# Graph layer on one core: the output computed transposed, with blocks of V stationary and adj moving, and rstd applied after the product with W1

### What is the reference?

```python
def reference(x, adj, L0_gnn_x, L0_gnn_weight, L0_gnn_bias):
    h = jnp.maximum(_layernorm(x, axis=-1), 0.0)          # x: 4096 x 256
    support = jnp.concatenate((adj @ h, adj, L0_gnn_x), axis=1)
    return x + support @ L0_gnn_weight + L0_gnn_bias       # adj: 4096 x 4096, all float32
```

### What does the change do?

The sums are kept transposed: PSUM holds blocks of 128 output features by 512 output rows. A block of V (128 rows by 128 features, high or low) is stationary, and 512 columns of adj (high or low) move in every product. Each block is multiplied by three such products instead of a 512-column and a 256-column one. The output rows are done in 4 passes of 1024; a chunk still covers 256 rows of V but 1024 of output, so each load of adj is 1 MB, and the inputs L0_gnn_x are the first chunk of each pass. The split blocks have a ring of three. The normalisation subtracts only the mean before the transpose (now on VectorE); rstd multiplies the product with W1 as W2 is added. The residual comes in a transposed copy of x, and the bias is one value for each partition, so a bank is emptied by one instruction. W1 and W3 are loaded from ScalarE's queue. All loops are written out. The core of the diff:

```diff
-WARMUP = 9
+G = 512
+PASSES = N // (2 * G)
+RAW = 4
+HL = 3
+WARMUP = 14
...
+            load_x(0)
+            sp.dma_start(raw[:, 0, 0:HALF], xg[0, :, 0:HALF]).then_inc(xg_half_loaded, 16)
+            load_w2(0)
+            load_x(1)
+            sp.dma_start(raw[:, 0, HALF:], xg[0, :, HALF:]).then_inc(raw_loaded[0], 16)
+            load_chunk(1)
...
+            act.dma_start(w1raw[:], w1).then_inc(w1_loaded, 16)
+            act.dma_start(w3raw[:], w3).then_inc(w3_loaded, 16)
...
-                    last = nc.scalar.activation(xn[:, b, k, :], X[:, bass.ds(s * TPC + k, 1), :], ACT.Identity,
-                                                bias=nmr[:, b, k:k + 1], scale=rstd[:, b, k:k + 1])
+                    last = nc.vector.tensor_scalar(xc[:, b, k], X[:, s % XRING, k], mv[:, b, k, 0:1], None,
+                                                   ALU.subtract)
...
-                    nc.vector.tensor_tensor(vf[:, b], vP[b], w2s[:, slot], ALU.add).then_inc(vf_ready, 1)
+                    last = nc.vector.scalar_tensor_tensor(out=vf[:, b, k], in0=vP[b][:, k], scalar=rstd[:, b, k:k + 1],
+                                                          in1=w2s[:, s % XRING, k], op0=ALU.mult, op1=ALU.add)
...
-                nc.vector.tensor_tensor(o, acc[:, bass.ds(par * TPG + j, 1), 1, :], tile, ALU.add)\
-                    .then_inc(half_added, 1)
-                dve.wait_ge(half_added, e * TPG + j + 1)
-                nc.vector.tensor_tensor(o, acc[:, bass.ds(par * TPG + j, 1), 0, :], o, ALU.add)\
-                    .then_inc(evacuated, 1)
+                    nc.vector.scalar_tensor_tensor(out=res[:, p % 2, j], in0=acc[:, (p % 2) * 4 + j],
+                                                   scalar=bias_s[:, j % 2:j % 2 + 1], in1=res[:, p % 2, j],
+                                                   op0=ALU.add, op1=ALU.add).then_inc(evacuated, 1)
...
-                nc.tensor.matmul(acc[:, bank], high, v, start=first, stop=False)
-                return nc.tensor.matmul(acc[:, bank, 0, :], low, v[:, 0, :], start=False, stop=last)
+                nc.tensor.matmul(acc[:, bank], V[:, kh, i, 0, n], high, start=first, stop=False)
+                nc.tensor.matmul(acc[:, bank], V[:, kh, i, 1, n], high, start=False, stop=False)
+                return nc.tensor.matmul(acc[:, bank], V[:, kh, i, 0, n], low, start=False, stop=last)
...
+            transpose(0)
+            project(0)
+            pe.wait_ge(w3L_ready, 1)
+            sum_half(0, 0)
+            transpose(1)
+            project(1)
+            sum_half(0, 1)
```

More of the change, by code:

```diff
@@ L15, with build @@
 F = 256
[L16 to L24, removed]
+FH = F // P
+G = 512
+PAIRS = N // (2 * P)
+STEPS = PAIRS + 1
+PASSES = N // (2 * G)
+CHUNKS = PASSES * STEPS
+RAW = 4
+HL = 3
+XRING = 4
 EPS = 1e-5
-WARMUP = 9
-assert ITER == TPG
-def build(nc, x, adj, xg, w1, w2, w3, bias, out):
+WARMUP = 14
+HALF = 2
+A11, A21, A12, A22 = range(4)
+def build(nc, xn, xt, adj, xg, w1, w2, w3, bias, out):
     f32 = mybir.dt.float32
@@ L81, in build @@
[L81 to L91, removed]
@@ L92, in build @@
-        xg_loaded = sem("xg_loaded")
-        ident_zero, ident_ready = sem("ident_zero"), sem("ident_ready")
-        warmed = sem("warmed")
+        bn = sb("bn", [P, 2, 2, 6])
+        mv = sb("mv", [P, 2, 2, 2])
+        sd = sb("sd", [P, 2, 2])
+        r0 = sb("r0", [P, 2, 2])
+        nwt = sb("nwt", [P, 2, 4, 2])
+        rstd = sb("rstd", [P, 2, 2])
+        xc = sb("xc", [P, 2, 2, F])
+        hH = sb("hH", [P, 2, FH, 2 * P], f32r)
+        hL = sb("hL", [P, 2, FH, 2 * P], f32r)
+        vf = sb("vf", [P, 2, 2, F])
@@ new lines, in build @@
+        acc = ctx.enter_context(nc.psum_tensor("acc", [P, 8, G], f32))
+        hT = [acc[:, 4 + b, :].rearrange("p (f n) -> p f n", f=FH) for b in range(2)]
+        vP = [acc[:, 6 + b, :].rearrange("p (k f) -> p k f", k=2) for b in range(2)]
+        w1_loaded, w3_loaded, bias_loaded = sem("w1_loaded"), sem("w3_loaded"), sem("bias_loaded")
+        x_loaded = [sem(f"x_loaded{i}") for i in range(XRING)]
+        w2_loaded = [sem(f"w2_loaded{i}") for i in range(XRING)]
+        raw_loaded = [sem(f"raw_loaded{i}") for i in range(RAW)]
@@ L95, in build @@
+        xg_half_loaded = sem("xg_half_loaded")
+        res_loaded = [sem(f"res_loaded{i}") for i in range(2)]
+        ident_zero, ident_ready, warmed = sem("ident_zero"), sem("ident_ready"), sem("warmed")
+        eps_ready = sem("eps_ready")
         bn_ready, mv_ready = sem("bn_ready"), sem("mv_ready")
@@ L118, in later @@
[L118 to L144, removed]
@@ L147, in groups @@
[L147 to L151, removed]
+        vH_ready, vL_ready = sem("vH_ready"), sem("vL_ready")
+        w1H_ready, w1L_ready = sem("w1H_ready"), sem("w1L_ready")
+        w3H_ready, w3L_ready = sem("w3H_ready"), sem("w3L_ready")
+        aH_ready, aL_ready, summed = sem("aH_ready"), sem("aL_ready"), sem("summed")
+        evacuated = sem("evacuated")
@@ L153, in _, with pass_of, pair_of, raw_count @@
+        out_stored = [sem(f"out_stored{i}") for i in range(2)]
+        tail_stored = sem("tail_stored")
+        block = ctx.enter_context(nc.Block())
+        def pass_of(c):
+            return c // STEPS
+        def pair_of(c):
+            return PAIRS if c % STEPS == 0 else c % STEPS - 1
+        def raw_count(c):
+            return 16 * (c // RAW + 1)
         @block.sync
         def _(sp):
-            def load_adj(g, c, slot):
-                sp.dma_start(raw[:, slot], adj[g, c]).then_inc(adj_loaded[slot], 16)
@@ L170, in _ @@
[L170 to L198, removed]
@@ new lines, in _ @@
+            sp.dma_start(raw[:, 0, 0:HALF], xg[0, :, 0:HALF]).then_inc(xg_half_loaded, 16)
[3 more added lines that the diff above has]
+            load_chunk(1)
+            load_x(2)
+            load_w2(1)
+            load_chunk(2)
+            load_x(3)
+            load_w2(2)
+            load_chunk(3)
+            load_w2(3)
+            for s in range(XRING, PAIRS):
+                sp.wait_ge(xc_ready, s - XRING + 1)
+                load_x(s)
+                sp.wait_ge(vf_ready, s - XRING + 1)
+                load_w2(s)
+                sp.wait_ge(aL_ready, 2 * (s - RAW + 1))
+                load_chunk(s)
@@ L201, in _ @@
+            for c in range(PAIRS, CHUNKS):
+                sp.wait_ge(aL_ready, 2 * (c - RAW + 1))
+                load_chunk(c)
+            for j in range(4):
+                sp.wait_ge(evacuated, (PASSES - 1) * 4 + j + 1)
+                sp.dma_start(out[PASSES - 1, :, j], res[:, (PASSES - 1) % 2, j]).then_inc(tail_stored, 16)
+            sp.wait_ge(tail_stored, 16 * 4)
         @block.gpsimd
@@ L206, in _ @@
                                     pattern=[[-1, P]], channel_multiplier=1).then_inc(ident_ready, 1)
[L208 to L215, removed]
+            pool.dma_start(bias_s[:], bias).then_inc(bias_loaded, 16)
@@ L259, in _, with load_res @@
-            for j in range(TPG):
-                tile = X[:, (GROUPS - 1) * TPG + j, :]
-                nc.gpsimd.tensor_tensor(tile, tile, bias_all[:], ALU.add).then_inc(biased, 1)
-            pool.wait_ge(out_stored, 16 * (GROUPS - 1))
+                pool.wait_ge(newton, s * 5 + 5)
+                nc.gpsimd.tensor_tensor(rstd[:, b], cube, r15, ALU.add).then_inc(rstd_ready, 1)
+            def load_res(p):
+                pool.dma_start(res[:, p % 2], xt[p]).then_inc(res_loaded[p % 2], 16)
@@ new lines, in _ @@
+            for s in range(PAIRS):
+                invert_root(s)
+                if s == 4:
+                    load_res(0)
+                if s == 8:
+                    load_res(1)
+            for p in range(PASSES - 1):
+                pool.wait_ge(evacuated, 4 * (p + 1))
+                pool.dma_start(out[p], res[:, p % 2]).then_inc(out_stored[p % 2], 16)
+                if p + 2 < PASSES:
+                    pool.wait_ge(out_stored[p % 2], 16 * (p // 2 + 1))
+                    load_res(p + 2)
@@ L324, in deviation, with h_high, v_high @@
+            def h_high(s):
+                act.wait_ge(hT_ready, s + 1)
+                if s >= 2:
+                    act.wait_ge(vP_ready, s - 1)
+                nc.scalar.activation(hH[:, s % 2], hT[s % 2], ACT.Relu).then_inc(hH_ready, 1)
+            def v_high(s):
+                act.wait_ge(vf_ready, s + 1)
+                nc.scalar.activation(V[:, :, s, 0, :], vf[:, s % 2], ACT.Copy).then_inc(vH_ready, 1)
+            def deviation(s):
                 act.wait_ge(mv_ready, s + 1)
[L325 removed]
+                if s >= 2:
@@ L326, in deviation @@
                     act.wait_ge(r0_ready, s - 1)
-                nc.scalar.activation(sd[:, b], mv[:, b, :, 1], ACT.Sqrt, bias=eps[:]).then_inc(sd_ready, 1)
-            def group(g, par):
-                split_xg_high(g)
-                with act.Fori(0, ITER) as i:
-                    for u in range(RING):
-                        split_high(g * CHUNKS + i * RING + u, u)
```

(233 more changed lines are left out.)

332 lines of the change are left out of this document (73 added, 259 removed).

### What did one profiled run look like?

How to read it: one execution, slowest core, us unless ns; L and a number is a source line. 1 busy time by engine, 2 the same in 40 slices (tenths; PEclk the granted TensorE clock), 3 DMA queues, 4 the chain that set the end, 5 groups by cost and what they waited for, 6 DMA issues and landing times.

```text
span 432.6 us, 7813 instructions
## 1 busy us (share of the span) xinstructions
PE 422.4 (98%) x2468; PEld 370.1 (86%) x2468; DVE 240.7 (56%) x331; ACT 183.0 (42%) x220; POOL 72.2 (17%) x185
## 2 busy tenths in 40 slices
PE   5999999999999999999999999999999999999996
PEld 5889999988888888888888888888888888888885
DVE  3888888773456444544446355644556344645442
ACT  4767677453334233423344233423343233423320
POOL 2354453400004000220004000310004000400002
PEclk9899999999999999999999999999999999999999
DMA  7966656364576456664566356644477356645502
GB/s 267 372 216 248 221 201 237 99 197 167 177 235 239 150 188 200 238 199 146 194 217 236 135 190 223 242 165 158 182 240 239 139 181 223 234 149 194 181 13 98
DMA packets 25451, 84.69 MB, mean 196 GB/s; under 512 B 2912, under 2 KB 3552, under 8 KB 25440
## 3 DMA queue, kind: packets, MB, share of 16 engines
q1 hardware_dynamic: 23472, 77.74, 52.2%
q0 software_dynamic: 1968, 6.82, 4.3%
HBM read 80.35 MB, written 4.19 MB: 195 GB/s over the span
## 4 chain that ended last, share of the span: by engine, by line
PE 94%; DMA 1%; DVE 1%; issue 1%; POOL 1%; ACT 1%; SPq 0%; DVEq 0%; ACTq 0%; POOLq 0%
PE acc L454 58%; PE acc L455 29%; PE acc L508 2%; PE acc L485 2%; PE acc L509 2%; PE acc L510 2%; DMA w1raw<-w 1%; DVE outs L364 0%; ACT xn L318 0%; POOL rstd L229 0%; SPq L163 0%; DVE outs L367 0%; DVE bn L388 0%; ACT w1H L286 0%; POOL nwt L227 0%
## 5 line engine op out<-in xcount | busy, mean ns | idle before, releaser
L454 PE MATMUL acc<-V,aH 128*128 (+1 forms) x1024 | 364.3, 400 | 0.0
L455 PE MATMUL acc<-V,aL 128*128 (+1 forms) x1024 | 287.5, 281 | 0.0
L348 DVE TENSOR_TENSOR aL<-raw,aH 128x1024 fp32r<-128x1024 f32 x128 | 159.4, 1246 | 159.3 <-ACT aH L270 159.3
L454 PEld LDWEIGHTS acc<-V,aH 128*128 128x128 f32 x1024 | 192.4, 188 | 46.6
L270 ACT ACTIVATE aH<-raw 128x1024 fp32r<-128x1024 f32 x128 | 135.4, 1060 | 205.9 <-PE acc L455 205.9
L455 PEld LDWEIGHTS acc<-V,aL 128*128 128x128 f32 x1024 | 193.5, 189 | 0.0
L257 POOL DMA_DIRECT2D out<-outs x7 | 4.0, 565 | 305.2 <-DVE outs L367 305.2
L254 POOL TENSOR_TENSOR X<-X,bias_all 128x256 f32 x28 | 31.2, 1142 | 1.8 <-ACT xn L318 1.6
L454 PE MATMUL acc<-V,xgH 128*128 128x512 f32 x64 | 23.9, 410 | 0.0
L318 ACT ACTIVATE xn<-X,nmr,rstd 128x256 f32 (+1 forms) x32 | 17.4, 591 | 3.9 <-POOL nmr L231 3.5
L508 PE MATMUL acc<-w1H,hH 128*128 128x256 f32 x64 | 18.6, 290 | 0.0
(11 more groups left out here) (37 smaller groups left out, 162.3 us busy)
## 6 DMA issues: line engine op xcount, KB each, us to landing
raw<-adj SPq DMA_DIRECT2D x128, 512.0 KB, 3.3
xgraw<-xg SPq DMA_DIRECT2D x8, 512.0 KB, 4.5
w2s<-w SPq DMA_DIRECT2D x16, 256.0 KB, 2.6
out<-outs POOLq DMA_DIRECT2D x7, 512.0 KB, 4.5
X<-x POOLq DMA_DIRECT2D x12, 256.0 KB, 2.9
X<-x SPq DMA_DIRECT2D x4, 256.0 KB, 6.8
out<-outs SPq DMA_DIRECT2D x4, 128.0 KB, 1.9
w3raw<-w SPq DMA_DIRECT2D x1, 256.0 KB, 3.0
```

The costliest lines, as they stand in the source:

```text
L348: nc.vector.tensor_tensor(aL[:, slot], raw[:, slot], aH[:, slot].bitcast(f32), ALU.subtract)\
L454: nc.tensor.matmul(acc[:, bank], high, v, start=first, stop=False)
L455: return nc.tensor.matmul(acc[:, bank, 0, :], low, v[:, 0, :], start=False, stop=last)
```

### How fast was the old version?

| what | before |
|---|---|
| time, median of 3 runs (lowest to highest) | 433.6 us (432.65 to 434.7) |
| span of the profiled execution | 432.6 us |
| PE (TensorE matmul) busy | 422.4 us, 98% |
| PEld (TensorE weight load) busy | 370.1 us, 86% |
| DVE (VectorE) busy | 240.7 us, 56% |
| ACT (ScalarE) busy | 183.0 us, 42% |
| POOL (GpSimd) busy | 72.2 us, 17% |
| DMA | 84.69 MB, mean 196 GB/s |
| mean granted TensorE clock | 0.995 of full speed |

### Faster or slower?

New time over old: 0.967, so faster.

| what | before | after |
|---|---|---|
| time, median of 4 runs each (lowest to highest) | 433.75 us (432.65 to 434.7) | 419.59 us (418.52 to 420.35) |
| ratio to before, 95% interval | | 0.967 (0.965 to 0.970) |
| span of the profiled execution | 432.6 us | 418.6 us |
| PE instructions, busy | 2468, 422.4 us | 1916, 408.6 us |
| mean granted TensorE clock | 0.995 | 0.995 |

What follows compares the result with a forecast made beforehand. The prediction took TensorE to bound the kernel, busy for 422.4 of 432.6 us. From 433.6 us it took 0.6 (products), 1.5 (start) and 2.6 (end), giving 428.9 us, range 424.5 to 433.8 us.

Steps and rivals of the forecast that it cites:

- The products cost by their columns, so the wide products bring nearly nothing (383.5 us against 384.1 us): Large sums on TensorE: 1,632 products of 512 columns cost about the same as 1,088 pairs of 768; 0.6 us gained.
- The first transposes come some 4 us earlier, 1.5 us is kept: Kernel start: early W1 and mean-only transposes start some 4 us sooner; TensorE's waits for work behind them leave 1.5 us.
- One instruction a bank keeps 2.6 us at the end: Kernel end: VectorE's 3.5 us of emptying falls to about 0.6 us, the store takes 0.3 us longer; 2.6 us kept.
- Gaps of 10 ns from the written-out program, or whole 1 MB chunks, could make it slower: Strongest way to slower: start waits for chunks, matmul gaps; some 16 us less the gains, about 445 us; slower 0.11.

### Why was the prediction wrong?

**The main cause.** The change was faster because TensorE spends time on each product beyond its columns, and the change cuts the products of the large sums from 2,176 to 1,632. In the later passes three products of 512 columns take 680 ns (226.7 ns each); with the same operands but the third product cut in two halves, in the order 512, 256, 512, 256, 1,536 columns take 693.3 ns. That is 0.417 ns a column and 13.3 ns a product. By this, 544 fewer products are worth 7.3 us; putting them back as half-width products cost 6.6 us (426.19 against 419.59 us), and 8.2 us in the order 512, 512, 256, 256 (427.80 us).

**The second cause.** The alternating 512 and 256 columns of the kernel before ran in a slow rhythm: 353.3 ns a pair, where 320 ns of columns and twice 13.3 ns make 346.7 ns. Over its last 816 pairs that is 5.4 us. With the same products in the order 512, 512, 256, 256 the kernel before took 428.09 us, 5.2 us less than the 433.30 us measured beside it. Neither the operands' roles, nor the half of the PSUM bank, nor a repeated stationary block sets this: with adj still stationary, two of seven groups ran at 346.7 ns a pair and five at 353.3 ns once one or two small products stood ahead of each group; with the 256-column products sent into either half of the bank in turn nothing moved (433.81 us); with V stationary, the widths in turns and never the same block twice in a row the time stayed low (424.76 us). The fast and the slow groups ran the same products at the same clock and much the same DMA rate (197 and 200 GB/s). So what decides lies outside a group's products; that it is the moment at which the stream starts fits, but no run set that moment by itself. The stream of equal 512-column products reached its 680 ns in every later pass, also behind small products.

The account from the two profiles: 10.9 us in the last 3,072 rows, of which 408 fewer products at 13.3 ns make 5.4 us and the rhythm (1,632 products at 16.7 instead of 13.3 ns) the other 5.4 us; 3.1 us in the first 1,024 rows, of which 136 fewer products make 1.8 us (an estimate by the same 13.3 ns) and 1.3 us is left for the start, with the rhythms of this first part not told apart from it; nothing at the end. Together 14.0 us, the difference of the spans.

**"The products cost by their columns, so the wide products bring nearly nothing (383.5 us against 384.1 us)": wrong, and the step that failed.** It counted 0.6 us where the fewer products (7.3 us) and the rhythm (5.4 us) gave 12.7 us. The distances of 0.23 and 0.12 us are almost exactly in the ratio of 512 to 256 columns, and that was taken for a cost by columns alone. The ratio was a coincidence of this stream: in the kernel before the product of 512 takes 236 ns and that of 256 takes 117 ns on average, so that the pair's 33 ns over its columns fall on them in about two to one. The same trace had rows against it, the products with W1, each of 256 columns with no wider ones between. TensorE's timeline in the first group, the second and the last of twelve in a row:

```profile
22.51 0.28 PE L509 MATMUL acc<-w1L,hH 128*128 128x256 f32 x1
...
23.71 0.28 PE L510 MATMUL acc<-w1H,hL 128*128 128x256 f32 x1
```

Ten distances make 1.20 us, 120 ns each. By columns alone a pair would then take 360 ns, not 353.3. At the 0.417 ns a column of the runs, 120 ns is 13.3 ns over the columns, and 1,632 products of 226.7 ns are 370 us, not 383.5 us.

The Trainium skill, in "TensorE: Matmul & The Clock Gate", section Back-to-back issue gap, gives the gap of an isolated product at the full clock as N/2.4 and 2.5 ns for N columns. The slope agrees with the 0.417 ns a column here; the fixed part is 13.3 ns in this kernel, where every product loads its own stationary block, so the measurement decides.

**"The first transposes come some 4 us earlier, 1.5 us is kept": near in both numbers, but not by the wait that was named.** They start at 6.16 instead of 10.82 us. What was to give most of this back was the work behind them, the split of a 1 MB chunk, rstd and V. Instead TensorE stood 3.2 us until 9.99 us because the products with W1 waited for the load and the split of W3. Of the 3.1 us gained in the first 1,024 rows about 1.3 us is left when the 1.8 us for fewer products is taken off. TensorE's waits say about as much: at 9.99 us the 0.4 us of transposes are done that the kernel before starts at 10.82 us, and later waits add up to 1.5 us against 1.4, so some 1.1 us is kept (an estimate). That this is near 1.5 us, which no row had given, is in part luck.

**"One instruction a bank keeps 2.6 us at the end": wrong.** The row at 426.82 us, at which VectorE starts to empty the first tile, was read as the end of TensorE's work. TensorE ran on, and its last product started at 428.52 us; from there to the end it is 4.1 us. After the change it is 4.1 us too: the last bank waits for its last product, takes 0.75 us to empty where 0.6 us was counted, and the store then ends 2.9 us later, where 2.6 us was counted (the 2.3 us of before and 0.3 us). Two of the four tiles of the kernel before were emptied before its last product started. The 2.6 us too much here hid part of the 12.1 us too little for the products: together with the start they leave the 9.3 us by which the forecast of 428.9 us was too high.

**"Gaps of 10 ns from the written-out program, or whole 1 MB chunks, could make it slower": did not happen.** TensorE shows no idle time before the products of the later passes, and three take 680 ns to the end.

### What carries over to other kernels?

Where TensorE is full and at its full clock, count its products as well as its columns: fit a time per column and a time per product from streams of different widths before concluding that regrouping the same columns brings nothing. Read a steady rhythm over many products, and look for a stretch of the same trace with another rhythm, since the distances of two widths in one alternating stream don't tell what each width costs by itself. At the end of a kernel, look up when the last product starts, not when the first tile is taken.

### What was not expected of the hardware?

- The same alternating products run in more than one steady rhythm at the same granted clock of 1.00. In the slow one the starts repeat every three pairs (232 and 118, 241 and 120, 235 and 114 ns), in the fast one a pair takes 346.7 ns; but for the first few pairs, either held for a whole group of 136 pairs. In the order 512, 512, 256, 256 four products took 696.7 ns, whichever operand was stationary. What in TensorE makes the rhythms stays open.
- The 13.3 ns of each product is the same in streams of 256 and of 512 columns, and at 512 columns with V or adj stationary. Whether it is the change of the stationary block wasn't tried: in every kernel here each product loads its own.
- At half the clock the time on top of the columns is gone. Between 12 and 15 us, after TensorE had stood idle for 3.2 us up to 10.82 us, the kernel before runs at a granted clock of 0.50, the level of 1.2 GHz. TensorE's timeline there:

```profile
12.20 0.63 PE L454 MATMUL acc<-V,xgH 128*128 128x512 f32 x1
12.63 0.41 PE L455 MATMUL acc<-V,xgL 128*128 128x256 f32 x1
12.84 0.63 PE L454 MATMUL acc<-V,xgH 128*128 128x512 f32 x1
13.27 0.41 PE L455 MATMUL acc<-V,xgL 128*128 128x256 f32 x1
13.48 0.41 PE L508 MATMUL acc<-w1H,hH 128*128 128x256 f32 x1
```

Two pairs take 1.28 us, which is 0.833 ns a column, twice the 0.417 ns of the full clock, with nothing left over for the products. So in such a stretch the cost is by columns alone, as the forecast had it, and by these rows fewer and wider products would bring nothing there (an estimate; no run tried it).
